# The last 1 MB store of pairwise interactions, sent as five transfers in place of one

## The edit

The store of the last tile of the last group is issued as five transfers, of 7, 7, 7, 7 and 4 runs, where there was one of 32. They add to a semaphore of their own, `narrow_stored`; the waits at the end count five transfers on it and one store fewer on the last slot's. The bytes and their places stay the same. All other stores are issued as before.

```diff
--- before.py
+++ after.py
@@ -39,6 +39,7 @@
     HALVED = 1
     TURN_AT = 5
     LINEAR_AT = 12
+    NARROW = 7
 
 
     TILE = 64
@@ -164,6 +165,7 @@
         early_stored = sem("early_stored")
         linear_made = sem("linear_made")
         linear_stored = sem("linear_stored")
+        narrow_stored = sem("narrow_stored")
 
         block = ctx.enter_context(nc.Block())
 
@@ -207,12 +209,21 @@
                     sp.wait_ge(act_moved, MOVED + m * len(BY_ACT) + (4, 5)[h])
                     sp.wait_ge(dve_moved, MOVED + m * len(BY_DVE) + (2, 3)[h])
                     b = HEAD_BATCHES + m * GROUP + h * BLOCK
-                    sp.dma_start(inter_out[b:b + BLOCK, :].rearrange("b (q f) -> q b f", q=RUNS),
-                                 inter[:, m % SLOTS, h, :]).then_inc(stored[m % SLOTS], DMA)
+                    runs = inter_out[b:b + BLOCK, :].rearrange("b (q f) -> q b f", q=RUNS)
+                    if m == GROUPS - 1 and h == TILES - 1:
+
+                        for q0 in range(0, RUNS, NARROW):
+                            q1 = min(q0 + NARROW, RUNS)
+                            sp.dma_start(runs[q0:q1], inter[q0 * BLOCK:q1 * BLOCK, m % SLOTS, h, :]
+                                         ).then_inc(narrow_stored, DMA)
+                    else:
+                        sp.dma_start(runs, inter[:, m % SLOTS, h, :]).then_inc(stored[m % SLOTS], DMA)
             sp.wait_ge(linear_stored, DMA)
             sp.wait_ge(early_stored, 4 * DMA)
+            sp.wait_ge(narrow_stored, -(-RUNS // NARROW) * DMA)
             for i in range(SLOTS):
-                sp.wait_ge(stored[i], TILES * DMA * (LOOPS + 1))
+                narrow = DMA if i == SLOTS - 1 else 0
+                sp.wait_ge(stored[i], TILES * DMA * (LOOPS + 1) - narrow)
 
         @block.gpsimd
         def _(pool):
```

## The computation

```python
def _L0_rec_ref(x, w, v):
    linear = w * x
    vv = v @ v.T
    inter = jnp.einsum('bi,bj,ij->bij', x, x, vv)
    B = x.shape[0]
    return jnp.concatenate([linear, inter.reshape(B, -1)], axis=1)
```

## The kernel as it stood

| what | value |
|---|---|
| time, median of 3 runs | 348.21 us (347.28 to 348.24) |
| the profiled execution: its time, its span | 344.7 us, 342.9 us |
| TensorE matmuls, busy | 284.1 us (83% of the span) |
| VectorE, ScalarE, busy | 218.9 us (64%), 174.6 us (51%) |
| moved by DMA | 136.33 MB, mean 398 GB/s |
| written to HBM | 134.74 MB |
| the hardware DMA queue of the stores | 97.4% of 16 DMA engines' span |

### Its profile

How to read it: one execution, slowest core, us unless ns; L and a number is a source line. 1 busy time by engine, 2 the same in 40 slices (tenths; PEclk the granted TensorE clock), 3 DMA queues, 4 the chain that set the end, 5 groups by cost and what they waited for, 6 DMA issues and landing times.

```text
span 342.9 us, 6407 instructions
## 1 busy us (share of the span) xinstructions
PE 284.1 (83%) x2204; PEld 212.2 (62%) x2204; DVE 218.9 (64%) x336; ACT 174.6 (51%) x315; POOL 9.0 (3%) x20
## 2 busy tenths in 40 slices
PE   7998999999999999898998998998888988950000
PEld 6776777777777777676676666666666656630000
DVE  5999888778777776756756656656657657630000
ACT  3775666655666665555555555555456546540000
POOL 5400000000000000000000000000000000000000
PEclk9999999999999999999999999999999999995555
DMA  5999999999999999999999999999999999999990
GB/s 130 383 407 397 390 379 414 418 416 421 416 421 417 422 419 423 418 421 421 420 421 417 421 415 423 416 422 417 421 416 423 416 419 416 417 421 419 424 386 27
DMA packets 26542, 136.33 MB, mean 398 GB/s; under 512 B 2528, under 2 KB 3872, under 8 KB 12192
## 3 DMA queue, kind: packets, MB, share of 16 engines
q1 hardware_dynamic: 26208, 135.88, 97.4%
q10 hardware_dynamic: 320, 0.26, 0.4%
HBM read 1.39 MB, written 134.74 MB: 397 GB/s over the span
## 4 chain that ended last, share of the span: by engine, by line
PE 46%; DMA 25%; DVE 12%; issue 5%; ACT 1%; ACTq 0%; DVEq 0%
PE bank L371 32%; DMA out_dram<-inter 25%; DVE fixed L479 7%; PE bank L359 7%; PE bank L329 5%; DVE moving L478 3%; DVE inter L522 1%; PE bank L270 1%; DMA x_sb<-in_r_x_dram 1%; ACT inter L451 1%; DVE inter L507 0%; ACTq L122 0%; PE bank L287 0%; DVEq L518 0%; PE bank L277 0%
## 5 line engine op out<-in xcount | busy, mean ns | idle before, releaser
L371 PE MATMUL bank<-moving,fixed 64*128 64x256 f32 x1792 | 225.3, 389 | 18.4 <-DVE fixed L479 18.4
L451 ACT ACTIVATE inter<-bank 128x512 f32<-128x512 f32 x280 | 155.5, 596 | 118.6 <-PE bank L371 66.6
L371 PEld LDWEIGHTS bank<-moving,fixed 64*128 64x128 f32 x1792 | 174.1, 186 | 65.8 <-issue 44.9
L522 DVE COPY inter<-bank 128x512 f32<-128x512 f32 x168 | 112.3, 686 | 79.4 <-DMA out_dram<-inter 56.2
L479 DVE TENSOR_TENSOR fixed<-bank,vT_blocks 128x1024 f32<-128x1024 f32 x56 | 68.0, 1215 | 0.0
L359 PE MATMUL bank<-x_sb,pick 32*128 (+1 forms) x110 | 38.2, 426 | 0.0
L359 PEld LDWEIGHTS bank<-x_sb,pick 32*128 32x128 f32 x110 | 16.1, 182 | 18.2 <-issue 18.2
L478 DVE TENSOR_TENSOR moving<-bank,vT 128x256 f32<-128x256 f32 x56 | 23.5, 419 | 2.2 <-PE bank L359 0.2
L329 PE MATMUL bank<-sides 32*128 32x256 f32 x240 | 21.6, 402 | 0.2 <-DVE sides L498 0.2
L438 ACT ACTIVATE inter<-bank 128x512 f32<-128x512 f32 x30 | 16.3, 594 | 7.4 <-PE bank L329 7.4
L507 DVE COPY inter<-bank 128x512 f32<-128x512 f32 x30 | 19.2, 682 | 1.1 <-PE bank L329 1.1
(11 more groups left out here) (35 smaller groups left out, 16.8 us busy)
## 6 DMA issues: line engine op xcount, KB each, us to landing
out_dram<-inter SPq DMA_DIRECT2D x126, 1024.0 KB, 25.7
out_dram<-inter SPq DMA_DIRECT2D x4, 256.0 KB, 4.9
out_dram<-inter SPq DMA_DIRECT2D x2, 512.0 KB, 6.0
x_rows<-in_r_x_dram SPq DMA_DIRECT2D x1, 512.0 KB, 8.1
out_dram<-linear SPq DMA_DIRECT2D x1, 512.0 KB, 12.2
x_sb<-in_r_x_dram SPq DMA_DIRECT2D x1, 480.0 KB, 7.5
w_rows<-in_L_rec_w_dram ACTq DMA_DIRECT2D x1, 128.0 KB, 6.5
x_pair<-in_r_x_dram ACTq DMA_DIRECT2D x1, 64.0 KB, 2.7
```

The source lines that it names most:

```text
L371: mm = pe.matmul(bank_at(i, pos)[:, t, :], fixed[i % 2][rows, 2 * two + t, :, :].rearrange("p q c -> p (q c)"), moving[i % 2][rows, :], st ...
L451: act.activation(inter[:, i, h, two * 2 * F:(two + 1) * 2 * F], bank_at(i, place(o))[:, :, :].rearrange("p t f -> p (t f)"), ACT.Copy).the ...
L522: dve.tensor_copy(inter[:, i, h, two * 2 * F:(two + 1) * 2 * F], bank_at(i, place(o))[:, :, :].rearrange("p t f -> p (t f)")).then_inc(dve ...
```

## On the chip

Run time went up by 0.76%.

The kernel became slower: 350.25 us median (346.77 to 351.16, 20 runs) against 347.9 us for the kernel before (344.28 to 348.43, 20 runs of the same comparison), a ratio of 1.0076 with a 95% interval of 1.0053 to 1.01. (The ratios here are those of the comparison on record and not quotients of the two medians; 350.25 / 347.9 is 1.0068.) The forecast was 345.8 us.

The account below looks back on a forecast made before the run. The prediction took the end to be a store drain finished by one lagging DMA engine; sparing it 8 rows of 0.30 us gave 348.2 - 2.4 = 345.8 us, range 344.4 to 348.5 (faster 0.72, slower 0.16).

Parts of the forecast that it names:

- The end is a drain of stores, and one engine ends it alone.: Kernel end: compute done before 310 us, then only stores drain; one DMA engine of sixteen lags by some 8 us.
- A row costs 0.30 us on that engine, a store's share of 8 rows 2.4 us.: Lagging engine, 335 to 342 us: about 23 rows of 8 KB, 0.30 us each; its last-store share takes 2.4 us.
- A run of four rows goes whole to one engine, so that 7 runs use seven engines.: Split last store: seven engines get 4 x 4 rows, four of these another 4, nine get none.
- The lagging engine is among the nine that get nothing.: Split last store: the laggard, if unfed, ends 8 x 0.30 = 2.4 us sooner, near 339.6 us.
- the rival that it named: Last store: laggard is among the seven fed, ends 2.4 to 3.6 us later, about 351 us; judged below seven in sixteen.
- By a sentence of the Trainium skill the laggard would be spared.: Last store: the skill calls engines 7 and 15 usually slower; lowest-numbered-first filling would spare both; no row numbers the laggard.
- The fed engines end just under cover.: Drain: fed engines, done near 334 us, get up to 12 rows more, 3.6 us, and end near 338.

## Review

### Why the prediction was wrong

The main cause of the measured outcome: the kernel ends when one late DMA engine, the laggard, has moved its rows (before the change it ended at 342.02 us and the next-latest engine at 335.36), and the split gave this engine 16 of the last store's 8 KB rows where it had 8. At 0.306 us a row that is 2.45 us; the median rose by 2.35 us, from 347.9 to 350.25.

- *The end is a drain of stores, and one engine ends it alone.* Right. Compute is over by about 310 us in both traces, and a DMA share of 0.06, one engine of sixteen, stands through the last six to seven microseconds of both.
- *A row costs 0.30 us on that engine, a store's share of 8 rows 2.4 us.* Right: its packets give 0.306 us a row, and no less when the other engines are idle.
- *A run of four rows goes whole to one engine, so that 7 runs use seven engines.* Right: after the change the DMA share from 335 to 340 us is that of six to eight engines, and the laggard's shares are 4 rows each. The Trainium skill says in "DMA: Bandwidth & Descriptors", section "Why a DMA increments its semaphore by 16 and not by 1", that a copy uses the largest number of engines up to 16 that divides the slowest dimension of both sides; the traces agree for 7 runs and 28 rows (seven engines, shares of 4 rows), and for 32 runs and 32 rows (shares of 2 rows).
- *The lagging engine is among the nine that get nothing.* This is the step that failed. The rows of before show that one engine lags, not which, and I put the odds against the seven fed ones below their count of seven in sixteen without a row for it. The runs settle it: in the trace of the changed kernel the laggard has four shares of the last store, one from each transfer of 7 runs. With the last store in transfers of 4 runs it has none and the kernel took 348.09 us, with transfers of 5 runs it has six and the kernel took 352.35; so it is the fifth engine to be filled, if the smaller transfer uses the first of the larger one's engines. The forecast fell with this step alone; the rival that it named, 8 to 12 rows more and 2.4 to 3.6 us later, is what happened, at its lower end: 8 rows more, 2.45 us.
- *By a sentence of the Trainium skill the laggard would be spared.* The Trainium skill, "DMA: Bandwidth & Descriptors", section "Latency and other measured facts", calls engines 7 and 15 usually slower, and ties its best guess at the cause to descriptors made by software. The stores here go by the hardware queue (`hardware_dynamic` in the profile of before, 135.88 MB), so this was weak ground for the odds. This case's measurement differs: the late engine was reached by the transfers of 5, 6 and 7 runs alike; if engines are filled from the lowest number, as the section on the semaphore says, it is engine 4. No trace here shows the numbers themselves.
- *The fed engines end just under cover.* With 12 rows more they do: after the change the laggard is alone from 341.4 us on. But the end near 334 us from which they were priced does not hold for all: one engine other than the laggard ended at 335.36. With transfers of 4 runs, 24 rows more, one of the four fed engines ended last, 1.0 us behind the next, at 345.01 us; the laggard with its old 8 rows would have ended at 345.04, so the gain was taken back.

One sum runs through the kernels that the laggard ends (before: 8 rows of the last store on it; each median is set against the kernel before in the same comparison, and the sum is 0.306 us times the rows above or below 8; the two agree to within 0.4 us):

| the last store, as dealt | laggard's rows | median less before, us | sum, us |
|---|---|---|---|
| 16, 4, 4, 4, 4 runs | 4 | 346.30 - 347.80 = -1.50 | -1.22 |
| one batch in each of four transfers | 8 | 347.55 - 347.81 = -0.26 | 0 |
| 7, 7, 7, 7, 4 runs (the change) | 16 | 350.25 - 347.90 = +2.35 | +2.45 |
| five of 6 runs, one of 2 | 20 | 351.12 - 347.81 = +3.31 | +3.67 |
| six of 5 runs, one of 2 | 24 | 352.35 - 347.81 = +4.54 | +4.90 |

The number of transfers is four to seven and follows no such order: five of them are both the fastest and, dealt otherwise, 4 us slower.

### What to carry to other kernels

Where a kernel ends in a drain of stores, read the DMA share of its last microseconds in sixteenths: a share of 0.06 is one engine, and the time is its rows, not the bytes of the whole core. Before moving work off a late engine, find out which one it is: two kernels whose transfers differ by one in the number of engines they use show by their times whether the added engine is the late one (348.09 us with four engines, 352.35 with five). And price the engines that take the work over from the latest of them, not from where most of them end.

### What the runs showed that was not expected

The laggard does not start late; it falls behind slowly. Each slot takes two stores, with 32 completions; the time from the 30th of them to the last tells how far the latest engine is behind the others. In the trace of before (us from the span's start of the last completion, and this lag in us):

```
at 101.2: 0.9   at 142.8: 2.7   at 184.1: 4.5   at 225.4: 5.8   at 267.2: 7.6   at 287.7: 8.2   at 342.4: 6.7
```

From about 100 to 288 us it loses 8.2 - 0.9 = 7.3 us in 187, close to 4%, while the stream as a whole runs at some 420 GB/s, and then it loses no more. After the change the lag grows the same way, from 0.9 us at 104 to 8.7 at 291. In the trace of before the last completions of successive slots come 5.2 us apart between 142.8 and 267.2 us, and 4.9 us apart from 308.2 us on, which is just 16 rows of 0.306 us; compute has ended by then. That is a hint and not a cause, for compute was busy before 100 us as well, and there the lag did not grow (0.9 us at 60.7 and at 101.2). What slows this one engine between these times no run here isolates; it stays open.
